# Latent attention: probabilities turned in 32x32 blocks by VectorE and moved through DRAM, in place of TensorE's transposes

## What was changed

The four transposes of a unit and the copy of their result are gone. VectorE turns the 128x512 tile of probabilities in 32x32 blocks, reading keys block by block; SyncE stores the result to DRAM (256 KB) and, once the store has landed, loads it back (256 KB, 512-byte pieces) so that keys lie on partitions in the order (k j) instead of (j k). The rows of `kv` must have the same order, so ScalarE writes a second, interleaved copy of `kvT` once per step, and the turn back reads that. VectorE's subtraction is gone too: the fold now carries the factor -1/8, so the scores are negated and scaled, VectorE takes their minimum, and ScalarE computes exp(min - score) straight from PSUM, one instruction per pair of heads, four per unit. Attending moves from three to four units behind the scores and has two PSUM banks in place of one; the projections through `vo_fold` move from slots 3 and 7 to slots 4 and 0.

```diff
--- before.py
+++ after.py
@@ -591,13 +591,14 @@
                         act.activation(hid[:, n // F0 % 2, n % F0, :], HIDDEN[n % 2], ACT.Silu,
                                        bias=w["b1"][:, n:n + 1]).then_inc(hid_ready, 1)
 
-                def copy_fold(fold, done, ready):
+                def copy_fold(fold, done, ready, scale):
 
                     heads = fold.rearrange("p (g i a) d -> p g a i d", i=4, a=2)
                     for g in range(2):
                         act.wait_ge(done, 2)
                         for par in range(2):
-                            act.activation(heads[:, g, par], tiles_of(m.bank(4 + 2 * g + par)), ACT.Copy).then_inc(ready, 1)
+                            act.activation(heads[:, g, par], tiles_of(m.bank(4 + 2 * g + par)), ACT.Copy,
+                                           scale=scale).then_inc(ready, 1)
 
                 def body(a, e, nxt):
                     if a is not None:
@@ -640,8 +641,8 @@
                         act.activation(gwT[:], THIRD[0:GT * E0, 0:P], ACT.Copy).then_inc(gwT_ready, 1)
                     activate(e, range(15, 16))
                     if e is None:
-                        copy_fold(latent.qk_fold, latent.qk_folded, latent.qk_fold_ready)
-                        copy_fold(latent.vo_fold, latent.vo_folded, latent.vo_fold_ready)
+                        copy_fold(latent.qk_fold, latent.qk_folded, latent.qk_fold_ready, -DHX ** -0.5)
+                        copy_fold(latent.vo_fold, latent.vo_folded, latent.vo_fold_ready, 1.0)
                     if a is None:
                         latent_inputs(act, m, latent, step_of(0, 1), 1, FOURTH)
                     if a is not None:
@@ -834,6 +835,8 @@
     KEYS = 2 * SEQ
     UNITS = 8
     UP = HP // 2
+    QUARTERS = P // QUARTER
+    SETS = 4
     PROJ = HP
     NORMS = 3
     LEAD = 2
@@ -849,31 +852,34 @@
         cn, xn, lat, kvT = latent.cn, latent.xn, latent.lat, latent.kvT
         share_n = sb("share_n", [P, 2, D])
         shareT = sb("shareT", [P, 2, P])
+        kvT_spread = sb("kvT_spread", [P, SB, KEYS])
         kv = sb("kv", [P, 2, SB, D])
         qT = sb("qT", [P, 2, SB, H, SEQ])
         probs = sb("probs", [P, 4, UP, KEYS])
-        probsT = sb("probsT", [P, 2, UP * P])
+        blocks = sb("blocks", [P, SETS, QUARTERS, UP, QUARTER])
+        probsT = sb("probsT", [P, SETS, QUARTERS, UP, QUARTER])
         top = sb("top", [P, 4, UP])
         total = sb("total", [P, 4, UP])
         attnT = sb("attnT", [P, 2, H, P])
         bank = m.bank
-        TURN_BANK, ATTN_BANK, OUT_BANK, PROJ_BANK, IN_BANK = 2, 3, 4, 5, 7
+        ATTN_BANK, OUT_BANK, PROJ_BANK, IN_BANK = 2, 4, 5, 7
 
         ln, kv_turned, kvT_ready = latent.ln, latent.kv_turned, latent.kvT_ready
         lns = NormSemaphores(sem, "lns")
+        spread_ready = sem("spread_ready")
         kv_turned_back = sem("kv_turned_back")
         kv_ready = sem("kv_ready")
         proj_done = sem("proj_done")
         q_ready = sem("q_ready")
         scores_done = sem("scores_done")
         top_ready = sem("top_ready")
-        less_top = sem("less_top")
         exp_ready = sem("exp_ready")
         sum_ready = sem("sum_ready")
         inverse_ready = sem("inverse_ready")
         probs_ready = sem("probs_ready")
-        probs_turned = sem("probs_turned")
-        probsT_ready = sem("probsT_ready")
+        blocks_turned = sem("blocks_turned")
+        blocks_stored = sem("blocks_stored")
+        probsT_loaded = [sem(f"probsT_loaded_{n}") for n in range(SETS)]
         attn_done = sem("attn_done")
         attn_ready = sem("attn_ready")
         out_done = sem("out_done")
@@ -895,6 +901,26 @@
 
         with nc.Block() as block:
 
+            @block.sync
+            def _(sp):
+                def spread(step, u):
+
+                    sp.wait_ge(blocks_turned, count(step, UNITS, u + 1))
+                    table = m.turned_blocks[u % SETS].rearrange("(p a) e -> p (a e)", p=P)
+                    sp.dma_start(table.rearrange("p (j e) -> p j e", j=QUARTERS),
+                                 blocks[:, u % SETS].rearrange("p j n q -> p j (n q)")).then_inc(blocks_stored, 16)
+                    sp.wait_ge(blocks_stored, count(step, 16 * UNITS, 16 * u + 16))
+                    sp.dma_start(probsT[:, u % SETS].rearrange("p g n q -> p g (n q)"),
+                                 table.rearrange("(g k) (j e) -> (k j) g e", g=QUARTERS, j=QUARTERS))\
+                        .then_inc(probsT_loaded[u % SETS], 16)
+
+                def body(step, k, ahead):
+                    for s in range(UNITS if ahead >= 0 else 2):
+                        if s >= 2 or not is_first(step):
+                            spread(step, s - 2)
+
+                run_steps(sp, STEPS, body, lead=LEAD)
+
             @block.tensor
             def _(pe):
                 def turn_inputs(step):
@@ -909,9 +935,9 @@
 
                 def turn_back(step, k):
 
-                    pe.wait_ge(kvT_ready, count(step, 2, 2))
+                    pe.wait_ge(spread_ready, count(step, 1, 1))
                     for seq in range(SB):
-                        mm = pe.transpose(bank(IN_BANK)[:, P * seq:P * seq + P], kvT[:, k, seq, :], w["ident"][:])
+                        mm = pe.transpose(bank(IN_BANK)[:, P * seq:P * seq + P], kvT_spread[:, seq, :], w["ident"][:])
                     mm.then_inc(kv_turned_back, 1)
 
                 def projection(step, k, n):
@@ -928,6 +954,7 @@
 
                     seq, half = unit(u)
                     pe.wait_ge(q_ready, count(step, PROJ, UP * half + UP))
+                    reach(pe, exp_ready, count(step, UNITS, u - 1))
                     for n in range(UP):
                         head = 2 * (UP * half + n)
                         mm = pe.matmul(bank(u % 2)[:, KEYS * n:KEYS * n + KEYS],
@@ -935,18 +962,12 @@
                                        kvT[:, k, seq, :], start=True, stop=True)
                     mm.then_inc(scores_done, 1)
 
-                def turn(step, u):
-                    reach(pe, probs_ready, count(step, UNITS, u + 1))
-                    reach(pe, probsT_ready, count(step, UNITS, u))
-                    for n in range(UP):
-                        mm = pe.transpose(bank(TURN_BANK)[:, P * n:P * n + P], probs[:, u % 4, n, :], w["ident"][:])
-                    mm.then_inc(probs_turned, 1)
-
                 def attend(step, k, u):
                     seq, _ = unit(u)
-                    pe.wait_ge(probsT_ready, count(step, UNITS, u + 1))
-                    reach(pe, attn_ready, count(step, UNITS, u))
-                    pe.matmul(bank(ATTN_BANK), kv[:, k, seq, :], probsT[:, u % 2, :], start=True, stop=True)\
+                    pe.wait_ge(probsT_loaded[u % SETS], count(step, 16 * UNITS // SETS, 16 * (u // SETS + 1)))
+                    reach(pe, attn_ready, count(step, UNITS, u - 1))
+                    pe.matmul(bank(ATTN_BANK + u % 2), kv[:, k, seq, :], probsT[:, u % SETS].rearrange("p g n q -> p n g q"),
+                              start=True, stop=True)\
                         .then_inc(attn_done, 1)
 
                 def project(step, t):
@@ -966,21 +987,21 @@
 
                 def body(step, k, ahead):
                     share = later(step, -LAG)
-                    for s in range(UNITS if ahead >= 0 else 4):
+                    for s in range(UNITS if ahead >= 0 else 5):
                         here, before = ahead >= 0, not is_first(step)
                         if s == 1 and exists(share):
                             turn_share(share)
-                        if here and s >= 2 or before and s < 2:
-                            turn(step, s - 2)
                         if here:
                             score(step, k, s)
-                        if here and s >= 3 or before and s < 3:
-                            if s == 3:
+                        if here and s >= 4 or before and s < 4:
+                            if s == 4:
                                 pe.wait_ge(kv_ready, count(step, 1, 1))
-                            attend(step, k if s >= 3 else 1 - k, s - 3)
+                            attend(step, k if s >= 4 else 1 - k, s - 4)
                         if ahead >= 1:
                             projection(later(step, 1), 1 - k, s)
-                        if s == 3 and before:
+                        if s == 0 and before:
+                            project(later(step, -1), 0)
+                        if s == 4 and before:
                             if exists(share):
                                 pe.wait_ge(shareT_ready, count(share, 1, 1))
                             project(later(step, -1), 1)
@@ -988,8 +1009,6 @@
                             turn_back(later(step, 1), 1 - k)
                         if s == 7 and ahead >= 2:
                             turn_inputs(later(step, 2))
-                        if s == 7:
-                            project(step, 0)
 
                 for n in range(PROJ):
```

(46 more changed lines are left out.)

## The computation

```python
def _L0_xattn_ref(x, latents, g1, b1, g2, b2, Wq, Wkv, Wout):   # x = context, latents = normed rows
    HEADS = 16; DIM_HEAD = 64
    xn = layer_norm(x, g1, b1)
    ln = layer_norm(latents, g2, b2)
    q = ln @ Wq
    kv_input = jnp.concatenate([xn, ln], axis=1)      # 64 + 64 keys per sequence
    k, v = jnp.split(kv_input @ Wkv, 2, axis=-1)
    q, k, v = (heads(q), heads(k), heads(v))
    scale = 1.0 / np.sqrt(np.sqrt(DIM_HEAD))
    logits = jnp.einsum('bhqd,bhkd->bhqk', q * scale, k * scale)
    w = jax.nn.softmax(logits.astype(jnp.float32), axis=-1).astype(logits.dtype)
    out = jnp.einsum('bhqk,bhkd->bhqd', w, v)
    return out.transpose(0, 2, 1, 3).reshape(b, l, INNER) @ Wout

# the whole kernel: two decoder layers of three blocks, f32, 64 sequences of 64 tokens, width 128
x = x + _L0_attn_ref(_layernorm(x), ...)
x = x + _L0_xattn_ref(ctx_1024, _layernorm(x), ...)   # the block that the change touches
x = x + _L0_ffn_ref(_layernorm(x), ...)
x = x + _L1_attn_ref(_layernorm(x), ...)
x = x + _L1_xattn_ref(_layernorm(x), ctx_1024, mask, ...)
x = x + _L1_ffn_ref(_layernorm(x), ...)
```

## The kernel as it stood

| what | value |
|---|---|
| time, median of 3 runs | 1877.33 us (1876.2 to 1882.63) |
| time of the profiled execution, and its span | 1871.53 us, 1869.5 us |
| granted TensorE clock, mean | 0.99 |
| busy over the span: PE, DVE, ACT, POOL | 95%, 64%, 47%, 33% |
| VectorE's subtraction L1117, 128 units | first starts at 422.3 us, last at 939.6 us (4.07 us apart in the mean) |
| 520 to 880 us: DVE maximum L1114, sum L1107, reciprocal L1109 | 692, 682, 178 ns each; 83.9 us idle before L1114, of which 82.8 for PE's scores |
| 520 to 880 us: ACT copies L1026, L1007, L1038 | 602, 590, 579 ns each |
| 520 to 880 us: POOL multiplication L1068 | 1041 ns each |
| 520 to 880 us: idle PE before L933, L949, L922, L957 | 0.0 us |

### Profiler output for the unedited kernel

One profiled execution on the slowest core, in us unless ns is written; L12 is line 12 of the kernel. 1 busy time (PEld: TensorE's weight loads), 2 busy tenths in 40 slices (PEclk: granted clock), 3 DMA queues, 4 the chain that ended last, 5 costly groups with the idle time before them and its releaser, 6 DMA issues. The chain is left out here.

```text
span 1869.5 us, 49517 instructions
## 1 busy us (share of the span) xinstructions
PE 1772.6 (95%) x19816; PEld 1325.0 (71%) x19816; DVE 1200.8 (64%) x2925; ACT 877.2 (47%) x1658; POOL 617.9 (33%) x744
## 2 busy tenths in 40 slices
PE   6999999999999999999999999989998899999878
PEld 5566666667888888888756667866777777777643
DVE  6677777647766667766644222227887777777757
ACT  2444444445555555555542222337774445554425
POOL 2111111013333333333322542343321444444527
PEclk9999999999999999999999999999999999999989
DMA  9200000000000000000020011221011333333311
GB/s 331 82 2 0 0 0 0 1 1 1 1 1 0 0 0 0 0 0 0 1 79 21 23 36 63 97 70 37 28 17 34 103 99 98 96 105 98 106 32 40
DMA packets 90148, 79.70 MB, mean 43 GB/s; under 512 B 8072, under 2 KB 84667, under 8 KB 89490
## 3 DMA queue, kind: packets, MB, share of 16 engines
q1 hardware_dynamic: 86674, 72.00, 12.3%
q0 software_dynamic: 3328, 5.58, 0.9%
HBM read 45.45 MB, written 33.88 MB: 42 GB/s over the span
## 5 line engine op out<-in xcount | busy, mean ns | idle before, releaser
L154 POOL TENSOR_TENSOR rstd<-var_eps,minus_half 128x2 f32<-128x2 f32 (+1 forms) x116 | 92.0, 794 | 408.1 <-DVE var_eps L148 408.0
L1068 POOL TENSOR_TENSOR xa_probs<-xa_probs,xa_total 128x512 f32<-128x512 f32 x128 | 133.2, 1041 | 196.2 <-DVE xa_total L1109 191.6
L1114 DVE TENSOR_REDUCE xa_top<-ps 128x4 f32<-128x512 f32 x128 | 88.1, 688 | 128.0 <-PE ps L933 126.7
L1029 ACT ACTIVATE xa_probs<-xa_probs 128x512 f32<-128x512 f32 x128 | 80.8, 631 | 157.2 <-DVE xa_probs L1117 157.2
L922 PEld LDWEIGHTS ps<-xa_kvT,pack_latent 128*128 128x128 f32 x512 | 96.5, 190 | 65.9 <-issue 43.8
L933 PE MATMUL ps<-xa_kvT,xa_qT 128*128 128x128 f32 x1024 | 135.3, 275 | 0.0
L949 PE MATMUL ps<-xa_probsT,xa_kv 128*128 128x512 f32 x256 | 133.2, 602 | 1.9 <-ACT xa_attnT L1038 1.8
L395 PEld LDWEIGHTS ps<-pack_moe,la_hid 128*128 128x128 f32 x1024 | 121.0, 192 | 17.4 <-issue 15.3
L382 PE MATMUL ps<-la_h2T,pack_moe 128*128 128x512 f32 x256 | 129.9, 616 | 3.1 <-ACT la_hid L591 3.1
L922 PE MATMUL ps<-xa_kvT,pack_latent 128*128 128x256 f32 x512 | 130.6, 380 | 1.4 <-PEq L343 1.4
L395 PE MATMUL ps<-pack_moe,la_hid 128*128 128x128 f32 x1024 | 125.2, 277 | 0.0
(11 more groups left out here) (351 smaller groups left out, 3890.5 us busy)
## 6 DMA issues: line engine op xcount, KB each, us to landing
turned_blocks<-ba_blocks SPq DMA_DIRECT2D x64, 256.0 KB, 2.5
ba_probsT<-turned_blocks SPq DMA_DIRECT2D x128, 128.0 KB, 2.7
expert_weights<-experts_dram SPq DMA_DIRECT2D x8, 768.0 KB, 5.6
result_pairs<-zeros SPq DMA_DIRECT2D x1, 4096.0 KB, 30.1
ca_got<-result_pairs SPq DMA_DIRECT2D x16, 256.0 KB, 2.6
slot_rows<-zeros SPq DMA_DIRECT2D x1, 2880.0 KB, 18.9
expert_rows<-slot_rows SPq DMA_DIRECT2D x8, 360.0 KB, 3.2
pack_moe<-moe_dram SPq DMA_DIRECT2D x1, 2312.0 KB
```

The source lines that it names most:

```text
L154: pool.tensor_tensor(m.rstd[:, 0:tiles], m.var_eps[:, 0:tiles], m.minus_half[:, 0:tiles], ALU.pow).then_inc(sem.rstd, 1)
L1068: pool.tensor_tensor(probs[:, u % 4], probs[:, u % 4], over(total[:, u % 4], 2, KEYS), ALU.mult).then_inc(probs_ready, 1)
L1114: dve.tensor_reduce(top[:, s % 4], scores, AX.X, ALU.max).then_inc(top_ready, 1)
```

## Timing with the edit

Run time went down by 1.7%.

The changed kernel takes 1844.39 us in the median of 4 runs (1840.36 to 1853.86), the kernel before 1876.76 us beside it: 32 us less, a ratio of 0.9831 (95% interval 0.9805 to 0.9857).

The account below looks back on a forecast made before the run. The prediction took TensorE to set the pace in the latent stage. From 1877 us it took 56 for the transposes, added 15 for VectorE and uneven units and 4 for the drain: 1840 us, range 1817 to 1872.

Parts of the forecast that it names:

- the 56 us for the transposes: Latent stage: four transposes leave each TensorE unit, which falls from 4.07 to about 3.63 us; 128 x 0.44 us saved.
- the 15 us put on VectorE and the uneven slots: Latent stage: 0.12 us lost per unit to VectorE at 86% with two score banks and to uneven TensorE units.
- the 4 us for the drain: End of the latent stage: the longer drain adds 4 us.
- the row's 0.60 us of busy time: TensorE's four transposes per unit: 0.60 us long by busy time, but the next matmul starts 0.44 us after their first.
- the 3.1 that the prediction took: VectorE, each unit: load stays near 3.1 us as a block transpose of 0.685 us replaces a 0.69 us subtraction.
- 1.3 us idle: TensorE's transposes, 520 to 880 us: only 1.3 us idle precedes them, read as TensorE setting the pace.
- 3.2: Load back from DRAM, each unit: taken as 3.2 us, the load here being twice as large as one of about 2.7.
- 11 us from the end of a unit's maximum to the landing: Each unit's chain: exponential 1.3, sum and reciprocal 1.0, GpSimd 1.1, VectorE's turn with wait 1.3, movement 5.8 us.
- roughly 2 us to spare: Each unit: attending comes about 14.5 us after the scores, 1.7 us precede the maximum's end, so the 11 us chain fits.
- The strongest counter-case: DMA queueing or a late VectorE turn: round trip over 15 us, units of 4.3 us, about 1910 us; slower given 0.11.
- The four short exponentials: ScalarE, each unit: the 0.63 us exponential becomes four of 128 columns, 1.15 us together, each paying the fixed part anew.

## Review

### Why the prediction was right, and which terms were off

The prediction said 1840 us (1817 to 1872): the kernel takes 1844.39 us, 32 us less than before. The direction, the cause and the total held. That the total came so near is partly luck: beside the 56 us for the transposes, the 15 us put on VectorE and the uneven slots did not come, the 4 us for the drain were too few, and three terms were missing (a wait for `kvT`, a slower start, and a wait that the change also takes away). Their errors nearly cancel. A step is eight units, a steady step one of the mid-stage.

**The main cause, shown: 32 transposes a step leave TensorE, which sets the pace.** Start to start a group of four costs 0.44 us, so 3.49 us a step. With transposes of the same number put back on TensorE, whose result nobody reads, and all the rest of the change kept, the kernel took 1875.95 us, the same as before (ratio 0.9991, interval 0.9971 to 1.001). That it is the distance between starts and not the row's 0.60 us of busy time that counts was right: the steady step with them is 32.75 us, and it is 29.27 us without them when the wait for `kvT` told below is out too.

**Where the 56 us shrank to 32.** The prediction gave back 15 of the 56 us, 0.12 us a unit or 0.96 us a step, for VectorE, near 86% busy, and for TensorE's uneven slots with only two banks of scores. Of that the steady step shows 0.09 us: it is 29.27 us with no wait for `kvT`, and 33.27 - 0.60 - 3.49 = 29.18 by the other terms. VectorE is busy 179.7 of 240 us (75%) from 540 to 780 us and was busy 165.7 (69%) before, 2.9 us a unit both times and not the 3.1 that the prediction took. Its large waits are for TensorE's scores:

```profile
DVE xa_top L1147 <- PE ps L960: 82.4, 26, 4.0
DVE xa_blocks L1135 <- POOL xa_probs L1095: 10.0, 17, 0.7
```

(the changed kernel's waits of VectorE, 460 to 870 us). What did take the time is a part of the diff that the prediction passed over, the projection through `vo_fold` moved from the end of slot 7 to behind the query projection of slot 0. The waits of TensorE in the changed kernel, 430 to 926 us:

```profile
PE ps L948 <- ACT xa_kvT L220: 13.9, 13, 1.1
PE ps L969 <- DMA xa_probsT<-turned_blocks: 11.2, 9, 2.4
PE ps L960 <- ACT xa_probs L1051: 2.4, 2, 1.7
```

The wait for `kvT` is 1.1 us in twelve of 13 steps (0.4 us in the other), and start to start it costs 1.35 us a step. With the attended rows projected ahead of the queries in slot 0 the wait fell to nothing and the kernel took 1834.89 us. The waits for the loaded probabilities that this view counts lie in the first and last steps of the stage, none between 520 and 860 us.

**The missing term: a small wait that TensorE's own idle time does not show.** The prediction read "1.3 us idle" as TensorE at its own pace. The weight loads before the transposes waited 6.2 us in 410 us for GpSimd's product, 0.5 us a step. With the subtraction removed from the kernel before, the exponential taken straight from PSUM and the transposes left, it took 1866.56 us, 11 us less (ratio 0.9949, interval 0.9921 to 0.9977), and this wait was gone. The change takes this with it. No run has the other half alone, the turn through DRAM with the subtraction kept. A steady step adds up: 33.27 before, less 0.60 for this wait, less 3.49 for the transposes, plus 1.35 for the wait on `kvT`, is 30.53 us; measured 30.62. The 0.09 us left is about what TensorE loses to the tightest unit, told next.

**The round trip was hidden in the steady steps, but one unit in eight had nothing to spare, and at the ends it was not hidden.** The load of 256 KB took 2.8 us, not 3.2, and store and load together 5.6. The prediction saw 11 us from the end of a unit's maximum to the landing and roughly 2 us to spare, the same for every unit. From the end of the minimum to the landing the trace has 10.7 us in the median of 80 units of the mid-stage, so the chain was sized right. For the first unit of each step it is 13.9 us: its probabilities are done, but VectorE stands up to 4.0 us at the minimum of the next unit, whose scores come behind TensorE's projection, and turns them only after that. In twelve steps from 496 to 833 us this unit's load landed 0.04 to 0.31 us before TensorE began to attend, and the second matmul of the pair came up to 0.25 us late, 0.08 us in the mean. So the uneven slots that the prediction named do reach TensorE, by this path, for a tenth of what it put on them. Whether the unit would have slack with the turn ahead of the next minimum no run shows. By the Trainium skill, "DMA: Bandwidth & Descriptors", section "Anatomy of one DMA — SWDGE (gpsimd) path", a transfer has about 2.0 us fixed plus its bytes at 436 GB/s, an estimate of 2.6 us for 256 KB; the measured 2.8 us agrees roughly, though these are issued by SyncE and the page's fit is for GpSimd's path. The strongest counter-case, a round trip on the path in every unit, did not happen.

**The four short exponentials were sized right.** They take 1.14 us together in the timeline and 1.15 in the mean (estimate 1.15), against 0.63 us of the one before, and ScalarE has room for them: it is busy 151.5 of 240 us from 540 to 780 us.

**The ends: the 4 us term should have been about 9.6.** From the last turn back (TensorE's four transposes of `kvT`, once a step) to the next stage's first matmul the changed kernel takes 926.32 - 868.86 = 57.5 us, the kernel before 953.97 - 900.39 = 53.6: 3.9 us more. That looks like the 4 us forecast and is not. The forecast had already taken off all 128 units' transposes, and 13 of these units, 5.7 us, lie in that stretch. So the longer drain cost 9.6 us. TensorE stands there for the round trip, which nothing covers any more: 8.8 us in six waits for the loaded probabilities and 1.8 us in one more before attending that is put down to no releaser. Its granted clock was 0.84 from 905 to 926 us, against 1.00 from 905 to 954 us before. At the other end, from TensorE's first matmul of the stage to its second turn back, the changed kernel takes 2.0 us more (439.98 - 415.24 = 24.7 us against 435.54 - 412.82 = 22.7) with three units' transposes, 1.3 us, gone: 3.3 us that no term of the prediction has. The stage itself starts 2.4 us later, after a granted clock of 0.92 against 0.96 from 15 to 60 us. In the two profiled executions with 0.85 there it starts at 417.1 us, and one of these is the kernel before with only the arithmetic changed; with the transposes put back into the changed kernel the clock there is 0.96 and the stage starts at 412.9 us. So this start does not go with the change.

**The sum by what was measured.** In the two profiled executions the stage takes 541.2 us before and 511.1 after, 30.1 less. The terms are 55.8 less for the transposes and, over the 14 steps between the second turn back and the last, 8.4 less for the weight loads' wait, 18.9 more for the wait on `kvT` (in the first of them waits for the loaded probabilities stand in its place) and 1.3 more for what is left, then 9.6 more at the end and 3.3 more at the start: 31.1 less.

### What to carry to other kernels

Where one engine sets the pace, work moved off it is worth its start-to-start distance in the dense stream, even when it comes back as a longer chain with DMAs in it, as long as the chain fits into the slots between producer and consumer; and two DMAs of 2.8 us fitted here in the steady steps. Slack is to be counted for each unit and not in the mean: an in-order engine that stands for the next unit's input holds back the finished work behind it. And where a stage drains, a long chain is in the open: work taken off the busy engine gives little there, so it is not to be counted twice. When a software pipeline is re-spaced, look at what each moved instruction used to cover: a block of independent work between a producer and its consumer hides the producer's latency, and an in-order engine loses it as soon as the block slips behind the consumer. A store that the issuing engine waits for is a rate as well as a latency: its time must stay below the period of the loop.

### What was not expected of the hardware

- ScalarE's interleaved copy of `kvT` (128x512, written with a step of four elements) takes 1176 ns, about twice the 579 to 602 ns of the dense copies of the same size out of PSUM in the kernel before (597 to 638 ns in the changed kernel). The source differs too, SBUF in place of PSUM, and no run separates the two. In the steady steps it cost nothing: the trace shows nobody waiting for it.
- A wait can lengthen the step and not appear as idle TensorE at all. The kernel before shows 0.0 to 1.3 us of idle time at its matmul groups, and its step was still 0.60 us longer than with the wait of the weight load removed.
- SyncE issues the load only after the store has landed, as the kernel is written. The Trainium skill, "DMA: Bandwidth & Descriptors", section "Two DMAs through the same engine are not ordered", asks for exactly this wait on the first DMA's semaphore; no run here leaves the wait out. Its price as a rate is what the run with each store done twice shows: 5.65 us a unit, and 2098.68 us in place of 1844.39.
